# Adapter products in fp32 tiles of 64 ranks, and the calls of every engine in a new order

## The diff under test

Six things are done together.

- B1, A2 and B2 are loaded straight into fp32 tiles, and no parts are made of them. The routed z1 and the weighed hidden values also stay fp32.
- The ranks lie on partitions: expert choice k takes rows 64k to 64k+63. Each `adapter_in` is one fp32 matmul of 64 rows x 128 columns against 256 tokens in place of two fp16 ones of 128 rows. `down` is two fp32 matmuls for a chunk that write two halves of the partitions of one bank in place of eight fp16 ones.
- The masks are spread on ScalarE and turned on TensorE at routing, so that `adapter_out` is one multiplication, and `turn_z2` is gone.
- T2 and HS have three buffers in place of two.
- `adapter_up` is one fp32 matmul of 512 columns for each row in place of two fp16 ones.
- The loops over chunks are replaced by a written-out list of calls on each engine, and on the DMA queue, in another order in all stages.

```diff
-        a2 = sb("a2", [P, FC, 2, ER], F16)
-        lb1h = sb("lb1h", [P, F], F16)
-        lb1l = sb("lb1l", [P, F], F16)
-        lb2h = sb("lb2h", [P, D], F16)
-        lb2l = sb("lb2l", [P, D], F16)
+        a2 = sb("a2", [P, FC, ER])
+        lb1 = sb("lb1", [P, F])
+        lb2 = sb("lb2", [P, D])
...
-            def high_hidden(g, c):
-                act.wait_ge(t2_rdy.sem, t2_rdy.count(g, c + 1))
-                if c >= 2:
-
-                    act.wait_ge(u2_used.sem, u2_used.count(g, c - 1))
-                act.activation(t2s[:, c % 2, 0, :], T2[:, c % 2, :], ACT.Copy).then_inc(t2_hi.sem, 1)
+            def expand_masks(g, b):
+                act.wait_ge(zz_rdy.sem, zz_rdy.count(g))
+                if g:
+                    act.wait_ge(masksT_ps.sem, masksT_ps.count(0))
+                for k, m in enumerate((5, 2)):
+                    last = act.activation(masks[:, b, k].rearrange("p (e r) -> p e r", r=R), sel[:, m, b, :].unsqueeze(2).to_broadcast([P, NE, R]), ACT.Copy, scale=SW)
+                last.then_inc(masks_rdy.sem, 1)
...
+                dve.wait_ge(masksT_rdy.sem, masksT_rdy.count(g))
+                dve.tensor_tensor(z2T[:, :], UB[:, 0:T], masksT[:, :], ALU.mult).then_inc(z2T_rdy.sem, 1)
...
             def adapter_in(g, c, k):
-                cs = slice(c * P, (c + 1) * P)
-                mm(HB[g][c][:, 0:T], lb1h[:, cs], zT[:, k, :], start=False, stop=False, skip_group_check=True)
-                return mm(HB[g][c][:, 0:T], lb1l[:, cs], zT[:, k, :], start=False, stop=True, skip_group_check=True)
+                rows = slice(k * ER, (k + 1) * ER)
+                return mm(HB[g][c][:, 0:T], lb1[rows, c * P:(c + 1) * P], zT[rows, :], start=False, stop=True, skip_group_check=True)
...
-            def down(c, at, hi, lo, first):
-                mm(UB[:, at:at + 2 * ER], hi, a2[:, c, :, :].rearrange("p h e -> p (h e)"), start=first, stop=False, skip_group_check=True)
-                return mm(UB[:, at:at + ER], lo, a2[:, c, 0, :], start=False, stop=(c == FC - 1), skip_group_check=True)
...
+            def down(g, c):
+                if (g, c) == (0, 0):
+                    pe.wait_ge(s_a2, 16)
+                pe.wait_ge(hs_rdy.sem, hs_rdy.count(g, c + 1))
+                mm(UB[0:ER, 0:T], a2[:, c, :], T2[:, c % RING, :], start=(c == 0), stop=(c == FC - 1), skip_group_check=True)
+                mm(UB[ER:P, 0:T], a2[:, c, :], HS[:, c % RING, :], start=(c == 0), stop=(c == FC - 1), skip_group_check=True).then_inc(down_done.sem, 1)
...
-                mm(bank[:, :], z2T[:, b, :], lb2h[:, :], start=False, stop=False, skip_group_check=True)
-                mm(bank[:, :], z2T[:, b, :], lb2l[:, :], start=False, stop=True, skip_group_check=True).then_inc(yf_ps.sem, 1)
...
+                mm(bank[:, :], z2T[:, b * S:(b + 1) * S], lb2[:, :], start=False, stop=True, skip_group_check=True).then_inc(yf_ps.sem, 1)
```

More of the change, by code:

```diff
@@ L444, in _, with load_columns @@
[L444 to L456, removed]
+            def load_columns():
+                sp.dma_start(cols[:, :], cols_d).then_inc(s_cols, 16)
@@ new lines, in load_values, with load_b1, load_a2, load_b2 @@
+            def load_values():
+                sp.dma_start(vst[:, :, :], ctx_d.rearrange("b t n -> t b n")).then_inc(s_vc, 16)
+            def load_b1(half):
+                sp.dma_start(lb1[half * ER:(half + 1) * ER], b1t_d).then_inc(s_b1, 16)
+            def load_a2():
+                sp.dma_start(a2[:, :, :], a2t_d.rearrange("(c p) n -> p c n", p=P)).then_inc(s_a2, 16)
+            def load_b2():
+                for half in range(2):
+                    sp.dma_start(lb2[half * ER:(half + 1) * ER], b2t_d).then_inc(s_b2, 16)
@@ new lines, in _ @@
+            load_columns()
+            load_piece(0)
+            load_x(1)
+            load_piece(1)
+            load_piece(2)
+            load_piece(3)
+            load_piece(4)
+            load_piece(5)
+            load_bkv()
+            load_piece(6)
+            load_piece(9)
+            load_piece(7)
+            load_rope()
+            load_piece(8)
+            load_b1(0)
+            load_b1(1)
+            load_piece(10)
+            load_values()
+            load_b2()
+            load_rows()
@@ L478, in rsqrt @@
                 return pool.tensor_tensor(dst, scratch, small[:, 1, 0:n], ALU.pow)
[L480 to L488, removed]
             def norm_scales(g):
-                n1.begin(g)
+                if g == 0:
+                    pool.wait_ge(s_const, N_CONST)
                 pool.wait_ge(stats1.sem, stats1.count(g))
@@ L782, in _ @@
             scale_q(1, 1)
+            make_base(1, 0)
+            make_base(1, 1)
+            high_weights(12)
             second_queries(0, 1, 1)
-            high_weights(W_OUT + 8)
-            for n in range(KVH):
-                exps(0, 1, n)
-                if n == 5:
-                    keep_values(0, 2)
+            exps(0, 1, 0)
+            exps(0, 1, 1)
+            exps(0, 1, 2)
+            exps(0, 1, 3)
+            high_weights(13)
+            exps(0, 1, 4)
+            exps(0, 1, 5)
@@ L808, in _ @@
-            for n in range(GB * KVH):
-                exps(1, *divmod(n, KVH))
+            high_weights(15)
+            expand_masks(0, 0)
+            expand_masks(0, 1)
+            gelu1(0, 0)
+            gelu1(0, 1)
+            gelu2(0, 0)
+            gelu2(0, 1)
+            second_queries(1, 0, 0)
+            gelu1(0, 2)
+            gelu1(0, 3)
+            high_sum(0, 0)
+            gelu2(0, 2)
+            gelu2(0, 3)
+            high_sum(0, 1)
+            high_sum(0, 2)
+            gelu1(0, 4)
@@ new lines, in _ @@
+            high_sum(0, 3)
+            gelu2(0, 4)
+            gelu1(0, 5)
+            gelu2(0, 5)
+            gelu1(0, 6)
+            high_weights(16)
+            gelu2(0, 6)
+            gelu1(0, 7)
+            gelu2(0, 7)
+            high_sum(0, 4)
+            high_sum(0, 5)
+            high_sum(0, 6)
+            gelu1(0, 8)
+            second_queries(1, 0, 1)
+            gelu2(0, 8)
+            second_queries(1, 1, 0)
+            gelu1(0, 9)
+            high_sum(0, 7)
+            gelu1(0, 10)
@@ new lines, in _ @@
+            gelu2(0, 9)
+            gelu2(0, 10)
+            high_sum(0, 8)
+            high_weights(17)
+            gelu1(0, 11)
+            gelu2(0, 11)
+            gelu1(0, 12)
+            high_sum(0, 9)
+            high_sum(0, 10)
+            gelu2(0, 12)
+            gelu1(0, 13)
+            second_queries(1, 1, 1)
+            gelu2(0, 13)
+            gelu1(0, 14)
+            high_sum(0, 11)
+            high_sum(0, 12)
+            high_sum(0, 13)
+            gelu1(0, 15)
+            gelu2(0, 14)
@@ new lines, in _ @@
+            gelu2(0, 15)
+            exps(1, 0, 0)
+            exps(1, 0, 1)
+            exps(1, 0, 2)
+            exps(1, 0, 3)
+            exps(1, 0, 4)
+            exps(1, 0, 5)
+            exps(1, 0, 6)
+            high_sum(0, 14)
+            high_sum(0, 15)
+            exps(1, 0, 7)
+            exps(1, 1, 0)
+            exps(1, 1, 1)
+            exps(1, 1, 2)
+            exps(1, 1, 3)
+            exps(1, 1, 4)
+            exps(1, 1, 5)
+            exps(1, 1, 6)
+            exps(1, 1, 7)
@@ L812, in _ @@
             router_exps(1)
-            act.activation(table_load[:, :], ones[:, 0:1], ACT.Gelu_apprx_tanh)
-            act.wait_ge(out_st.sem, out_st.count(0))
-            for c in range(FC + 2):
-                if c < FC:
-                    gelu(1, c, H1, f1_ps, h1_rdy, hs_rdy)
-                if c >= 2:
-                    high_hidden(1, c - 2)
-                if 1 <= c <= FC:
-                    gelu(1, c - 1, H2, f2_ps, h2_rdy, t2_rdy)
+            expand_masks(1, 0)
+            expand_masks(1, 1)
+            gelu1(1, 0)
+            gelu1(1, 1)
+            gelu2(1, 0)
+            gelu2(1, 1)
+            gelu1(1, 2)
+            high_sum(1, 0)
+            gelu1(1, 3)
+            gelu2(1, 2)
+            gelu2(1, 3)
+            gelu1(1, 4)
+            load_gelu()
+            gelu2(1, 4)
+            high_sum(1, 1)
+            high_sum(1, 2)
+            gelu1(1, 5)
+            gelu1(1, 6)
+            gelu2(1, 5)
+            high_sum(1, 3)
+            high_sum(1, 4)
+            gelu2(1, 6)
+            gelu1(1, 7)
+            gelu1(1, 8)
+            gelu2(1, 7)
+            gelu2(1, 8)
+            gelu1(1, 9)
+            high_sum(1, 5)
+            high_sum(1, 6)
+            high_sum(1, 7)
+            gelu1(1, 10)
+            gelu2(1, 9)
+            high_sum(1, 8)
+            gelu1(1, 11)
+            gelu2(1, 10)
+            gelu2(1, 11)
+            gelu1(1, 12)
+            high_sum(1, 9)
+            high_sum(1, 10)
+            gelu1(1, 13)
+            high_sum(1, 11)
+            gelu2(1, 12)
+            gelu2(1, 13)
+            gelu1(1, 14)
+            gelu1(1, 15)
+            gelu2(1, 14)
+            gelu2(1, 15)
```

(221 more changed lines are left out.)

844 lines of the change are left out of this document (419 added, 425 removed).

## The computation

```python
u1 = einsum('nd,erd->ner', x, A1)            # 8 experts x rank 8 = 64 columns
for k in range(2):                           # the two best experts of each token
    oh = one_hot(idx_topk[:, k], 8)
    z1 = (u1 * oh[:, :, None]).reshape(N, 64)
    h = gelu(x @ W1.T + b1 + z1 @ B1_rf * 2.0)      # F = 2048
    u2 = einsum('nf,erf->ner', h, A2)
    z2 = (u2 * oh[:, :, None]).reshape(N, 64)
    y = h @ W2.T + b2 + z2 @ B2_rf * 2.0
    res = res + w_topk[:, k:k + 1] * y
```

## Where the time went without the edit

| what | value |
|---|---|
| time, median of 3 runs | 282.45 us (280.26 to 284.42) |
| the profiled execution | 284.8 us; its slowest core, core 2: span 282.9 us |
| spans of cores 0 to 3 | 280.8 to 282.9 us, mean granted clock 0.843 to 0.859 |
| spans of cores 4 to 7 | 274.4 to 278.1 us, mean granted clock 0.911 to 0.930 |
| TensorE matmul (PE) busy | 244.5 us (86%), 1970 instructions |
| VectorE (DVE) busy | 179.4 us (63%) |
| ScalarE (ACT) busy | 136.1 us (48%) |
| GpSimd (POOL) busy | 86.4 us (31%) |

### Its profile

The page is one execution under the profiler, slowest core; times in us unless marked ns, Lnnn a source line. Parts: engine busy times, 40 slices in busy tenths (PEclk is TensorE's granted clock), DMA queues, the critical chain, the costliest instruction groups (busy, mean ns, idle before and its releaser), DMA issues.

```text
span 282.9 us, 5162 instructions; the slowest of 8 cores (274.4 to 282.9 us)
## 1 busy us (share of the span) xinstructions
PE 244.5 (86%) x1970; PEld 159.8 (56%) x1970; DVE 179.4 (63%) x371; ACT 136.1 (48%) x278; POOL 86.4 (31%) x116
## 2 busy tenths in 40 slices
PE   7699988999486896599987997879999979999994
PEld 7665833566064332388765886533345855777751
DVE  1779868588258464675896489774565655544454
ACT  2598747467365253035765552644500446444440
POOL 1796693799921000110111011420101012111120
PEclk9888888888655685578867888899999999999999
DMA  6999564401700000076040000000001000000001
GB/s 168 333 326 226 88 139 160 151 0 32 264 2 0 0 2 0 0 194 255 2 151 1 2 0 2 0 1 2 0 0 39 37 0 3 2 0 2 0 3 74
DMA packets 10392, 18.85 MB, mean 67 GB/s; under 512 B 3456, under 2 KB 4480, under 8 KB 9728
## 3 DMA queue, kind: packets, MB, share of 16 engines
q1 hardware_dynamic: 10368, 18.52, 22.3%
HBM read 17.47 MB, written 1.05 MB: 65 GB/s over the span
## 4 chain that ended last, share of the span: by engine, by line
PE 45%; issue 15%; POOL 9%; DVE 4%; ACT 4%; DVEq 0%; POOLq 0%; ACTq 0%
PE bank L1532 13%; PE bank L1489 11%; POOL ffn_scratch L556 4%; PE bank L1439 3%; PE bank L1352 3%; PE bank L1423 2%; PE bank L1446 2%; PE bank L1509 2%; PE bank L1378 2%; POOL w L486 1%; PE bank L1494 1%; PE bank L1495 1%; POOL region_b L520 1%; PE bank L1263 1%; PE bank L1510 1%
## 5 line engine op out<-in xcount | busy, mean ns | idle before, releaser
L717 ACT ACTIVATE OUT<-bank,cols 128x256 f32<-128x256 f32 x64 | 29.8, 469 | 52.9 <-PE bank L1495 44.7
L556 POOL TENSOR_TENSOR ffn_scratch<-ffn_scratch 128x256 f16<-128x256 f32 x32 | 23.4, 731 | 103.5 <-ACT ffn_scratch L724 103.5
L1489 PE MATMUL bank<-xnT_then_h3T,w 128*128 128x256 f16 x384 | 53.0, 297 | 0.0
L1532 PE MATMUL bank<-w_in_and_w_out_then_w,hs 128*128 128x512 f16 x192 | 46.8, 381 | 0.7 <-DVE w_in_and_w_out_then_w L844 0.7
L1489 PEld LDWEIGHTS bank<-xnT_then_h3T,w 128*128 128x128 f16 x384 | 40.1, 106 | 9.3
L1047 DVE TENSOR_TENSOR hs<-ffn_scratch,hs 128x256 f16<-128x256 f32 x32 | 21.6, 675 | 32.3 <-ACT hs L726 32.3
L1532 PEld LDWEIGHTS bank<-w_in_and_w_out_then_w,hs 128*128 128x128 f16 x192 | 18.0, 98 | 19.6 <-issue 3.1
L935 DVE TENSOR_REDUCE Qp<-bank 128x4 f32<-128x512 f32 x32 | 20.2, 685 | 3.7 <-PE bank L1403 3.7
L477 POOL TENSOR_TENSOR nrm<-mv,small 128x1 f32<-128x1 f32 x8 | 1.8, 223 | 67.4 <-DVE mv L851 67.4
L1494 PE MATMUL bank<-zT,lb1h 128*128 128x256 f16 x64 | 18.0, 292 | 1.0 <-DVE rhoB L1018 0.6
L1495 PE MATMUL bank<-zT,lb1l 128*128 128x256 f16 x64 | 17.9, 292 | 0.0
(11 more groups left out here) (214 smaller groups left out, 500.8 us busy)
## 6 DMA issues: line engine op xcount, KB each, us to landing
hs<-in_w1t SPq DMA_DIRECT2D x4, 1024.0 KB, 5.9
region_b<-in_w2t SPq DMA_DIRECT2D x4, 1024.0 KB, 9.4
X<-in_x SPq DMA_DIRECT2D x2, 512.0 KB, 6.9
hs<-in_w_in SPq DMA_DIRECT2D x2, 512.0 KB, 6.9
region_b<-in_w_in SPq DMA_DIRECT2D x2, 512.0 KB, 10.9
region_b<-in_w_out SPq DMA_DIRECT2D x1, 1024.0 KB, 16.4
region_b<-in_b1t SPq DMA_DIRECT2D x2, 512.0 KB, 6.2
out_x<-OUT SPq DMA_DIRECT2D x4, 256.0 KB, 2.1
```

The lines of the kernel that those rows point to most:

```text
L556: pool.tensor_tensor(t2s[:, s, 1, :], T2[:, s, :], t2s[:, s, 0, :], ALU.subtract).then_inc(t2_lo.sem, 1)
L717: act.activation(out[:, c % 2, :], HB[g][c][:, 0:T], ACT.Gelu_apprx_tanh, bias=b1c[:, c:c + 1], scale=1.0 / (SX * SW)).then_inc(done.sem, 1)
L1489: mm(HB[g][c][:, 0:T], w1[:, wp, k, cs], h3T[:, xp, k, :], start=(k == 0 and (xp, wp) == PASSES[0]), stop=False, skip_group_check=True)
L1532: mm(bank[:, :], hs[:, xp, c, b * S:(b + 1) * S], w2[:, wp, c, :], start=(c == 0 and (xp, wp) == PASSES[0]), stop=False, skip_group_check= ...
```

## Forecast, written ahead of the run

TensorE was taken to bound group 1's chunks, and group 0's less tightly, with GpSimd's low parts in the early chain. From 282.4 us, -4 - 4 + 4.5 - 3 gave 276 us, 80% range 266 to 287.

## Timing with the edit

The kernel now needs 9.8% less time.

| kernel | time (us) | ratio to the kernel before (95% interval) |
|---|---|---|
| before | 278.9 to 284.4 | 1 |
| changed | 253.1 and 256.4 | 0.902 (0.881 to 0.923) |

The change makes the kernel about 27 us faster, outside the predicted range of 266 to 287 us. In the other four executions of the changed kernel (277.1 to 281.4 us) cores of one die ran at a lower clock, so that such executions are left out of the table, and for the same reason the trace of before is read on core 4 (span 274.8 us), on the die that was not disturbed.

A forecast was written before the change was run, and what follows sets the result against it.

The forecast's parts named there:

- GpSimd's early low parts: Early stretch: GpSimd's 4.04 us of low parts, read as the adapters', stand in the chain; removing them was priced at -4 us.
- freer chain in group 0's chunks: Group 0's chunks: dropping the extra ScalarE and GpSimd step regains a third of TensorE's 13 us idle, -4 us.
- fp32 products: Adapter and down products on TensorE: 1.0 us a chunk against 0.78, +7 us over 32, partly hidden in group 0, so +4.5.
- the last term: New order of calls: work on fetched data starts a little earlier and gaps in the attention fill, -3 us.
- The shorter end: End of the kernel: one multiplication and no turning, offset by the slower fp32 product behind it, 0 us.
- way to the other side: Chunks: 64-wide tiles do not overlap, 2.0 us a chunk, +39 us for +7, near 297 us; slower by over 2%: 0.20.

## Afterwards

### Why the prediction was wrong

The prediction was 276 us by four terms: -4 us for GpSimd's early low parts, -4 us for a freer chain in group 0's chunks, +4.5 us for fp32 products, and -3 us for the new order. The measured time is 253 to 256 us.

**The failed step is the last term.** The order of calls was priced at -3 us, as a little earlier start and some filled gaps, and it carries the whole gain: against the new tiles in the old order it is worth some 33 us. The main cause of the measured outcome is the new order of the calls. The new tiles in the old order of calls took 287.9 us, 2% more than before, and with group 1's adapter products put in pairs 280.6 us, no different from before. The same tiles in the new order take 253 to 256 us. Read from the traces of the new tiles in the old and in the new order, the gain lies in these places:

- Before the first hidden product, 14 us. From the start to there TensorE idled 24.9 us and was busy 85.1 us at a mean clock of 0.89 in the old order; in the new one it idles 17.6 us and is busy 78.3 us at 1.00, with 24 warm-up products more (1.5 us). So about half of the gain is the same products at a higher clock: 24 of the products of 512 columns there took 8.0 us in the old order and take 5.5 us in the new one. The prediction counted idle time only as idle time.
- In group 0's chunks, 8 us: TensorE idled 5.0 of 51 us in the old order and never in the new one, and its work fell by 3 us, as that run of warm-up products was moved out of the stretch to the idle time ahead of it and the down products (hidden values against A2) were batched.
- Behind the chunks and in group 1's, 12 us, mostly because adapter products stand in pairs (21.0 us became 11.9) and down products in batches.

With the old order only up to the first hidden product the kernel took 276.9 us, with the old order only behind it 274.3 us. So no single stretch has the gain. Moving one or two calls of TensorE and VectorE in the early stretch brought 1 to 2 us each. What the order brings also hangs on the side work: with B1's parts and GpSimd's part in W1 put back into the new order, the kernel took 263.0 us. The new order with the old tiles was not run.

Without its last term the prediction came to 279 us, and the new tiles in the old order took 287.9. So the other terms missed as well, by 9 us and to the other side, and hid a part of the first miss.

**GpSimd's early low parts, -4 us.** The size held in the old order, where the first hidden product came at 110.0 us in place of 114.1. The reading behind it did not, so this is luck. The 4.04 us in the chain wrote the low part of a W1 piece, which the change moves to VectorE and does not remove. The tile names of the row said so; a quarter of B1's low part, ahead of it in the chain, took 1.11 us. In the new order the same work weighs more: with it put back the kernel took 263.0 us, 8 to 9 us more.

**The chain in group 0's chunks, -4 us.** In the old order the idle time of the 51 us fell by 5.8 us, from 10.8 to 5.0, and all of it was spent on longer products, so that no time came of it. The prediction had used this idle time twice, as a gain here and to hide a part of the longer products. With ScalarE's and GpSimd's part of every chunk put back into the new order, that stretch stayed at 42.8 us.

**The shorter end, 0 us.** It held: from the last W2 product to the end of the span both kernels take about 5 us.

**The fp32 products, +4.5 us.** The mechanism, overlap of neighbouring tiles, was right, and the size was low. A chunk was priced at 1.0 us and measures 1.11 in the new order: 0.63 for the two adapter products and 0.48 for the down products. So 0.33 x 32 = 10.6 us, and not 7, came onto TensorE. The price was taken for granted whatever the order. Where the old order puts the down products between the two adapter products, each adapter product costs 0.62 us alone and a chunk 1.83 us. A swap of these two calls alone gave 7.3 us. The prediction's way to the other side, tiles that do not overlap, was thus a matter of their order.

The Trainium skill, "TensorE: Matmul & The Clock Gate", section "Why this matters for your kernels", says of matmuls with few rows that one alone takes as long as a full one and that the gain is in tiles running together. The trace agrees with the second half: two products 0.63 us, one 0.62 us. A full one of 128 rows in fp32 stands in no run here.

### What to carry to other kernels

When a diff also reorders calls, price the order stretch by stretch, from TensorE's idle time and from the clock of the busy time behind it, before anything else. Small tiles pay only where they stand next to each other in the instruction stream, so a new tile shape and the order of its calls are one change. Compare stretches that hold the same work, counted in products: two that start at the same time need not. A call moved into a gap gains little where the chain of waits runs over another engine, as it did over GpSimd here: look at the chain, and at what ScalarE and VectorE do in that gap, first.

### What the runs showed of the hardware

- A 64-row fp32 product of 256 columns that stands alone between other shapes costs as much as two side by side, 0.62 against 0.63 us. The down products cost 0.59 us alone and 0.43 us each further on in a batch.
- VectorE and GpSimd held each other up. In the old order, two element-wise operations of VectorE on 2048 columns took 3.1 us each beside GpSimd's work, and GpSimd's operations on 512 columns, 1.27 us just before, took 3.20 us (timeline; start us, us, engine):

```profile
58.41 1.27 POOL L539 TENSOR_TENSOR region_b<-region_b 128x512 f32<-128x512 f32 x1
...
63.33 6.21 DVE L817 SCALAR_TENSOR_TENSOR w<-hs,w 128x2048 f16<-128x2048 f32 x2
64.19 3.20 POOL L537 TENSOR_TENSOR region_b<-region_b 128x512 f32<-128x512 f32 x1
67.47 3.20 POOL L539 TENSOR_TENSOR region_b<-region_b 128x512 f32<-128x512 f32 x1
```

  In the new order the same VectorE operations met only GpSimd's one-column operations and took 2.28 us, and one of those grew from 0.20 to 1.90 us. It began behind VectorE's and ended with it, at 62.4 us:

```profile
60.11 2.28 DVE L935 SCALAR_TENSOR_TENSOR w<-hs,w 128x2048 f16<-128x2048 f32 x1
...
60.55 1.90 POOL L555 TENSOR_TENSOR wn<-ss 128x1 f32<-128x1 f32 x1
```

  This explains hardly anything of the early 14 us, since it lengthens the chain of waits in both orders: by the two steps of 3.20 us for 1.27 in the old one, and in the new one by steps of 1.88, 0.74 and 2.24 us that take 0.16, 0.55 and 0.19 us in the old. Both come to about 4 us, an estimate from these rows. The Trainium skill, "SBUF — State Buffer", section "SBUF: two separate sides", says that the two engines share a port pair as an exclusive lock and that the loser blocks for the whole instruction. The trace agrees: the one-column operation was held until VectorE's had ended.
